# A fused attention, MLP and gated-MLP layer: wk in column quarters, a new order at the ends of units, the last tile in four pieces

**Trace summary.** How to read it: one execution, slowest core, us unless ns; L and a number is a source line. 1 busy time by engine, 2 the same in 40 slices (tenths; PEclk the granted TensorE clock), 3 DMA queues, 4 the chain that set the end, 5 groups by cost and what they waited for, 6 DMA issues and landing times.

```text
span 1451.7 us, 18718 instructions; the slowest of 8 cores (1445.9 to 1451.7 us)
## 1 busy us (share of the span) xinstructions
PE 1401.3 (97%) x7076; PEld 659.0 (45%) x7076; DVE 559.2 (39%) x1018; ACT 421.8 (29%) x734; POOL 188.5 (13%) x100
## 2 busy tenths in 40 slices
PE   3899999999999999999999999999999999999997
PEld 1444444445454444444444444544444444444443
DVE  4755544345761112112112565652222222223566
ACT  2523434331584221221221444541111011101224
POOL 0432121113746000000010112200000000000000
PEclk9999999999999999999999999999999999999999
DMA  9332111055715733033020112250002100100112
GB/s 212 111 73 74 44 44 30 1 94 140 202 30 97 122 58 58 1 59 58 0 88 0 44 48 66 91 166 24 0 22 95 58 1 1 58 1 1 58 59 116
DMA packets 16216, 90.99 MB, mean 63 GB/s; under 512 B 2048, under 2 KB 2176, under 8 KB 13440
## 3 DMA queue, kind: packets, MB, share of 16 engines
q1 hardware_dynamic: 13824, 62.53, 13.1%
q0 software_dynamic: 2304, 27.26, 11.3%
HBM read 108.66 MB, written 8.39 MB: 81 GB/s over the span
## 4 chain that ended last, share of the span: by engine, by line
PE 90%; DVE 5%; issue 2%; ACT 1%; DMA 1%; DVEq 0%; SPq 0%; ACTq 0%
PE P L838 26%; PE P L1040 21%; PE P L809 15%; PE P L366 9%; PE P L419 6%; PE P L946 3%; PE P L744 3%; PE P L603 1%; PE P L1006 1%; DMA xsA<-xkv 1%; PE P L401 1%; PE P L313 1%; DVE ln L202 1%; ACT qn L456 1%; DVE ln L203 1%
## 5 line engine op out<-in xcount | busy, mean ns | idle before, releaser
L838 PE MATMUL P<-S,GB 128*128 128x512 bf16 x1776 | 389.5, 379 | 0.0
L1040 PE MATMUL P<-T,S 128*128 128x512 bf16 x1408 | 305.7, 379 | 0.0
L845 DVE TENSOR_TENSOR R<-R,P 128x1024 f32<-128x1024 f32 x111 | 135.5, 1220 | 386.8 <-PE P L838 386.8
L838 PEld LDWEIGHTS P<-S,GB 128*128 128x128 bf16 x1776 | 173.8, 98 | 209.2
L809 PE MATMUL P<-T,S 128*128 128x512 bf16 x1024 | 225.3, 379 | 0.0
L1040 PEld LDWEIGHTS P<-T,S 128*128 128x128 bf16 x1408 | 137.7, 98 | 165.9
L366 PE MATMUL P<-S,HT 128*128 128x512 bf16 x704 | 161.9, 384 | 1.2 <-ACT Ering L406 1.2
L821 ACT ACTIVATE GB<-P,pv 128x512 bf16<-128x512 f32 x128 | 86.1, 686 | 252.1 <-PE P L809 252.1
L1050 ACT ACTIVATE sl<-P 128x512 bf16<-128x512 f32 x88 | 52.5, 596 | 364.2 <-PE P L1040 358.2
L809 PEld LDWEIGHTS P<-T,S 128*128 128x128 bf16 x1024 | 100.0, 98 | 120.5
L1053 DVE SCALAR_TENSOR_TENSOR GB<-sl,P 128x512 bf16<-128x512 bf16 x88 | 60.5, 688 | 210.9 <-PE P L1040 210.3
(11 more groups left out here) (111 smaller groups left out, 980.3 us busy)
## 6 DMA issues: line engine op xcount, KB each, us to landing
S<-wff POOLq DMA_DIRECT2D x8, 2048.0 KB, 16.1
xsA<-xkv SPq DMA_DIRECT2D x16, 512.0 KB, 7.0
xsB<-xkv SPq DMA_DIRECT2D x16, 512.0 KB, 3.8
R<-xkv SPq DMA_DIRECT2D x16, 512.0 KB, 13.3
xsD<-xkv SPq DMA_DIRECT2D x16, 512.0 KB, 4.0
y<-R SPq DMA_DIRECT2D x15, 512.0 KB, 2.6
S<-wgT SPq DMA_DIRECT2D x3, 2048.0 KB, 10.2
S<-wuT SPq DMA_DIRECT2D x3, 2048.0 KB, 8.7
```

Of the source, the lines that this page charges most:

```text
L838: tk = p.pe(lambda e, hc=hc, hf=hf: e.matmul(P[pr][:, hf * 512:(hf + 1) * 512], gb[:, hc * 512 + tile * 128:hc * 512 + tile * 128 + 128], ...
L845: t_R[i] = p.ve(lambda e: e.tensor_tensor(rrow(i), rrow(i), P[pr][:, :], ALU.add), tk, t_R[i])
L1040: tk = p.pe(lambda e, c=c, hc=hc, b=b, sw=sw: e.matmul(bank(b), S[sw][:, c * 1024 + hc * 128:c * 1024 + hc * 128 + 128], T[:, c * 2048 + t ...
```

**Starting point.**

- median of 3 executions: 1453.32 us (lowest 1453.13)
- the profiled execution: 1453.23 us, span 1451.7 us
- spans of the cores: 1445.9 to 1451.7 us
- TensorE busy: 1401.3 us, 97%
- VectorE, ScalarE, GpSimd busy: 559.2, 421.8, 188.5 us
- TensorE on the chain that ended last: 90%

**Task.**

```python
def layer_norm(x, g, b):
    ...
    return (x - mu) * jax.lax.rsqrt(var + EPS) * g + b

def linear_attn(q, k, v):
    scale = DH ** (-0.25)
    q = jax.nn.softmax(q * scale, axis=-1)
    k = jax.nn.softmax(k * scale, axis=-2)
    context = jnp.einsum('bhnd,bhne->bhde', k, v)
    return jnp.einsum('bhnd,bhde->bhne', q, context)

# attention block, x is (4, 4096, 1024), 4 heads of 256
h = layer_norm(x, ln1_g, ln1_b)
q, k, v = h @ wq, h @ wk, h @ wv            # each split in heads
r = x + linear_attn(q, k, v) @ wo + bo
h = layer_norm(r, ln2_g, ln2_b)
r = r + gelu(h @ w_ff1 + b_ff1) @ w_ff2 + b_ff2
x = _layernorm(x + (r @ w_d + b_d))
# gated MLP, hidden 3072, integer weights scaled by 1/127
x = _layernorm(x + (silu(x @ wg) * (x @ wu)) @ wdown)
```

**Modification.** Five things. wk is stored on the host in four quarters of 256 columns; the first four tiles are projected a quarter at a time, and the later K matmuls read two quarters and write two 256-column parts of a bank. The start is emitted anew: pv and cb go by ScalarE's DMA queue, the x tiles 0 to 3 are asked for at once, and GpSimd instead of VectorE normalises them. In tiles 16 to 27 the maximum and exponentials of q are emitted ahead of the remaining transposes' evictions and of the context pass. In the w_d drain the Newton steps of tiles 14 and 15 come behind the gated products. The last tile is made in four pieces of 256 columns and stored over two queues in parts of 640 and 384 columns.

```diff
-        if j < 8:
-            load_x(j + 8)
-        elif 8 <= j < 10:
+        if 4 <= j < 10:
             load_x(j + 8)
...
-    def proj(i, pr, w, wt):
+    def proj(i, pr, w, wt, split=False):
...
+            out = P[pr][:, hf * 512:(hf + 1) * 512]
+            if split:
+                out = out.rearrange("p (q n) -> p q n", q=2)
...
-    wk_ap = lambda c, hf: S[0][:, hf * 4096 + c * 512:hf * 4096 + c * 512 + 512]
+    wk4 = S[0][:, :].rearrange("p (q c n) -> p q c n", q=4, c=8)
+    wk_ap = lambda c, hf: wk4[:, 2 * hf:2 * hf + 2, c, :]
...
-    def K_half(i, hf):
+    def K_quarter(i, q):
...
+        out = bank(b)[:, 0:256]
         for c in range(8):
             tk = p.pe(lambda e, c=c: e.matmul(
-                bank(b), ht[:, c * 512 + i * 128:c * 512 + i * 128 + 128], wk_ap(c, hf),
+                out, ht[:, c * 512 + i * 128:c * 512 + i * 128 + 128], wk4[:, q, c, :],
                 start=(c == 0), stop=(c == 7)),
-                t_ht[i][c // 2], t_wk[2 * hf + c // 4], free[b], sig=(c == 7))
+                t_ht[i][c // 2], t_wk[q], free[b], sig=(c == 7))
...
+    def norm_pool(j):
+
+        t, mu, rs = t_ln[j]
+        t_xn[j] = p.gp(lambda e: e.tensor_scalar(xh(j), xs(j), mu, rs,
+                                                 ALU.subtract, ALU.mult), t)
+
+    for j in range(4):
+        load_x(j)
+    load_wk(0)
+    load_wk(1)
+    load_x(4, t_wk[0])
+    load_x(5, t_wk[1])
+    A1(0)
+    norm_pool(0)
+    A1(1)
+    norm_pool(1)
+    load_wk(2, t_wk[0])
+    load_x(6, t_wk[2])
+    T_tile(0)
+    A1(2)
+    norm_pool(2)
+    T_tile(1)
+    K_quarter(0, 0)
+    A1(3)
+    norm_pool(3)
+    load_wk(3, t_wk[1])
+    load_x(7, t_wk[2])
+    for j in range(8, 12):
+        load_x(j, t_wk[3])
     t_one = p.dma("sync", "ones", ones[:, :], pv_d[:, 66:194])
+    T_tile(2)
+    K_quarter(1, 0)
+    K_quarter(0, 1)
+    T_tile(3)
     A1(4)
+    K_quarter(2, 0)
+    K_quarter(1, 1)
     A1(5)
     A2(4)
+    K_quarter(3, 0)
+    K_quarter(2, 1)
+    K_quarter(0, 2)
+    T_tile(4)
+    A1(6)
+    A2(5)
+    K_quarter(3, 1)
+    for i in range(1, 4):
+        K_quarter(i, 2)
+    T_tile(5)
     for i in range(4):
-        K_half(i, 1)
+        K_quarter(i, 3)
         acc_add(i)
-        if i >= 2:
-            T_tile(i + 2)
-        A(i)
+        if i >= 1:
+            A2(i + 5)
+            A1(i + 6)
...
+        if own:
+            if i > 16:
+                Q_tr(i - 1)
+            if last:
+                T_fill(u + 1, 0)
+            tk = Q_mm(i, 1)
+            Q_max(i, 1, tk)
+            if last:
+                T_fill(u + 1, 1)
+            Q_exp(i, 1)
+            if last:
+                T_fill(u + 1, 2)
+            G_pass(g - 1, c, 2)
+            A(i)
+            if last:
+                T_fill(u + 1, 3)
+            Q_norm(i)
+            G_add(g - 1, c, 2)
+            continue
...
-        t_l3[i] = rstd_dve(*ln_stats(rrow(i), t_u[i]))
+        t_l3[i] = ln_stats(rrow(i), t_u[i])
+        if i < 14:
+            t_l3[i] = rstd_dve(*t_l3[i])
...
-        if 3 <= s < 19:
+        if 3 <= s < 17:
             x3_act(s - 3)
...
             U0(2 * (s - 16))
             U0(2 * (s - 16) + 1)
+            if s in (17, 18):
+                t_l3[s - 3] = rstd_dve(*t_l3[s - 3])
+                x3_act(s - 3)
...
-        for hf in range(2):
-            b = 2 * pr + hf
+        for k in range(4):
+            b = 4 + k
+            ob = bank(b)[:, 0:256]
...
+        out[0] = p.dma("sync", "y", y_d[i * 128:(i + 1) * 128, 384:1024],
+                       rrow(i)[:, 384:1024], tv)
+        out[1] = p.dma("scalar", "y2", y_d[i * 128:(i + 1) * 128, 0:384],
+                       rrow(i)[:, 0:384], ta)
```

More of the change, by code:

```diff
@@ L176, in build_nc @@
     iv = at("iv", 16, F32, oM + 1472)
+    l4 = at("l4", 24, F32, oM + 1344)
     ones = at("ones", 128, F32, oM + 1536)
@@ L255, in load_x @@
             prev = t_xn[j - 8]
+            assert prev is not None
         elif j >= 18:
@@ L365, in proj @@
             ws += wt if n == 0 else []
-            tk = p.pe(lambda e, c=c, hf=hf: e.matmul(
-                P[pr][:, hf * 512:(hf + 1) * 512],
-                ht[:, c * 512 + t * 128:c * 512 + t * 128 + 128],
+            out = P[pr][:, hf * 512:(hf + 1) * 512]
+            if split:
+                out = out.rearrange("p (q n) -> p q n", q=2)
+            tk = p.pe(lambda e, c=c, hf=hf, out=out: e.matmul(
+                out, ht[:, c * 512 + t * 128:c * 512 + t * 128 + 128],
                 w(c, hf), start=(c == 0), stop=(c == 7)), *ws, sig=(n == 15))
@@ L380, in K @@
     def K(i, pr):
-        tk = proj(i, pr, wk_ap, t_wk)
+        tk = proj(i, pr, wk_ap, t_wk, split=True)
         g2 = t_g[i // 8 - 2][7] if i >= 16 else None
@@ L394, in acc_add @@
         t_accs[i] = t_acc[0]
-    def K_half(i, hf):
-        b = (2 * i + hf) % 6
+    def K_quarter(i, q):
+        b = kq[0] % 6
+        kq[0] += 1
         ht = HT[0]
+        out = bank(b)[:, 0:256]
         for c in range(8):
             tk = p.pe(lambda e, c=c: e.matmul(
-                bank(b), ht[:, c * 512 + i * 128:c * 512 + i * 128 + 128], wk_ap(c, hf),
+                out, ht[:, c * 512 + i * 128:c * 512 + i * 128 + 128], wk4[:, q, c, :],
                 start=(c == 0), stop=(c == 7)),
-                t_ht[i][c // 2], t_wk[2 * hf + c // 4], free[b], sig=(c == 7))
+                t_ht[i][c // 2], t_wk[q], free[b], sig=(c == 7))
         t_htfree[0] = tk
-        t_E[i] = p.se(lambda e: e.activation(er(i)[:, hf * 512:(hf + 1) * 512], bank(b),
+        t_E[i] = p.se(lambda e: e.activation(er(i)[:, q * 256:(q + 1) * 256], out,
                                              AF.Exp, scale=0.25), tk)
         free[b] = t_E[i]
+    kq = [0]
     def G_pass(g, c, bk):
@@ L444, in Q_mm, with Q_max, Q_exp, Q_norm @@
         return proj(i, pr, wx_ap(1), [t_wq])
-    def Q_soft(i, pr, tk, middle):
+    t_qm = [None] * 32
+    t_qe = [None] * 32
+    def Q_max(i, pr, tk):
+        o = 16 * (i % 2)
+        t = p.ve(lambda e: e.tensor_reduce(
+            qs[:, o:o + 4], P[pr][:, :].rearrange("p (h d) -> p h d", h=4), AX.X, ALU.max), tk)
+        t_qm[i] = p.ve(lambda e: e.tensor_scalar(qs[:, o + 4:o + 8], qs[:, o:o + 4], -0.25,
+                                                 None, ALU.mult), t)
+    def Q_exp(i, pr):
         s = i % 2
         o = 16 * s
-        ps = P[pr]
         q = qn[:, s * 1024:(s + 1) * 1024]
[L451 to L454, removed]
         for h in range(4):
             te = p.se(lambda e, h=h: e.activation(
-                q[:, h * 256:(h + 1) * 256], ps[:, h * 256:(h + 1) * 256], AF.Exp,
+                q[:, h * 256:(h + 1) * 256], P[pr][:, h * 256:(h + 1) * 256], AF.Exp,
                 bias=qs[:, o + 4 + h:o + 5 + h], scale=0.25,
-                accum_out=qs[:, o + 8 + h:o + 9 + h]), t, t_qsl[s])
+                accum_out=qs[:, o + 8 + h:o + 9 + h]), t_qm[i], t_qsl[s])
         free[2 * pr] = free[2 * pr + 1] = te
-        middle()
-        t = p.ve(lambda e: e.reciprocal(qs[:, o + 12:o + 16], qs[:, o + 8:o + 12]), te)
+        t_qe[i] = te
+    def Q_norm(i):
+        s = i % 2
+        o = 16 * s
+        q = qn[:, s * 1024:(s + 1) * 1024]
+        t = p.ve(lambda e: e.reciprocal(qs[:, o + 12:o + 16], qs[:, o + 8:o + 12]), t_qe[i])
         for h in range(4):
@@ L483, in Q_tr @@
         free[b] = t_QT[i0]
[L486 to L489, removed]
+    t_pv = p.dma("scalar", "pv", pv[:, :], pv_d[:, 0:66])
+    t_cb = p.dma("scalar", "cb", cb[:, :], cb_d[:, :])
+    p.se(lambda e: e.activation(ln[:, 191:192], pcol(CEPS, 0), AF.Ln), t_pv)
     t_wk = []
-    for k in range(4):
-        t_wk.append(p.dma("gpsimd", "wk%d" % k, S[0][:, k * 2048:(k + 1) * 2048],
-                          wk_d[:, k * 2048:(k + 1) * 2048], t_wk[k - 2] if k >= 2 else None))
@@ L494, in build_nc, with load_wk @@
-    for j, after in ((2, t_wk[0]), (3, t_wk[0]), (4, t_wk[2]), (5, t_wk[2]),
-                     (6, t_wk[3]), (7, t_x[4])):
-        load_x(j, after)
-    t_one = p.dma("sync", "ones", ones[:, :], pv_d[:, 66:194])
[L498 to L504, removed]
+    def load_wk(q, *toks):
+        t_wk.append(p.dma("gpsimd", "wk%d" % q, S[0][:, q * 2048:(q + 1) * 2048],
+                          wk_d[:, q * 2048:(q + 1) * 2048], *toks))
@@ L505, in build_nc @@
+    A1(3)
[4 more added lines that the diff above has]
+        load_x(j, t_wk[3])
+    t_one = p.dma("sync", "ones", ones[:, :], pv_d[:, 66:194])
+    T_tile(2)
+    K_quarter(1, 0)
+    K_quarter(0, 1)
+    T_tile(3)
     A1(4)
-    K_half(3, 0)
+    K_quarter(2, 0)
+    K_quarter(1, 1)
     A1(5)
     A2(4)
+    K_quarter(3, 0)
[7 more added lines that the diff above has]
+        K_quarter(i, 2)
@@ L526, in build_nc @@
             T_tile(i + 2)
-        if own and i > 16 and not last:
-            Q_tr(i - 1)
+        if own:
[17 more added lines that the diff above has]
+            continue
         if last and g > 0:
@@ L531, in build_nc @@
             T_fill(u + 1, 1)
```

(49 more changed lines are left out.)

**Effect.** Change in run time: -1.2%.

The changed kernel takes 1435.94 us (median of four executions, lowest 1434.99) against 1453.68 us for the kernel before: a ratio of 0.9877, with a 95% interval of 0.9857 to 0.9896. That is 17.7 us or 1.2% less time, where 24 us less were forecast.

A forecast was written before the change was run, and what follows sets the result against it. TensorE, busy 97% of the span, was taken to bound the kernel, so only its idle or slowed time could be won. Gains of 13 + 10 + 2.5 = 25 us, less 1 for slippage, gave 1429 us, range 1420 to 1440.

The forecast's parts named there:

- the start: Before K of tile 7: reordered loads, GpSimd normalisations and quarters of wk bring that tile from 65.66 to near 52 us; gain 13 us.
- the ends of the units: After each unit's last tile: q's maximum and exponentials ahead of the evictions remove 7.5 us of waits and slower matmuls; gain 10 us.
- The drain: In the w_d drain: tile 15's Newton chain behind the products frees them, but the last transpose waits for it; gain 2.5 us.
- the end: Last tile, VectorE late: four pieces cost about 0.5 us more, the split store gives as much back; zero.
- slippage: Allowance of 1 us taken off the 25 us sum of the gains.
- The term's 3 us for slowed matmuls: Behind the unit-end waits: matmuls run at the lower clock, 4.82 against 3.62 us, about 3 us in all with the third place.
- The way to a slower kernel: K's 448 matmuls, in two pieces of 256 columns, might each take 65 ns longer: 29 us, a time of 1457 us.

**Why the prediction was right in its time and wrong in two of its terms.**

The kernel became 17.7 us faster, from 1453.68 to 1435.94 us, because two idle stretches of TensorE were shortened: the start, worth 8.6 us (with the old start put back the kernel took 1444.5 us), and the ends of the units, worth about 10 us (with the maximum and exponentials of q put back behind the evictions it took 1446.3 us). The drain gave nothing (with its old order back the kernel took 1434.9 us) and the end lost about half a microsecond. The forecast was 1429 us with a range of 1420 to 1440, from terms of 13 (start), 10 (unit ends), 2.5 (drain) and 0 us (end), less 1 us for slippage. No errors cancelled: one term came out as forecast, and the others all fell short, by 3.5 to 4.4 us at the start, 3 to 4 us in the drain and some 0.5 us at the end. The range was wide enough for that.

**The ends of the units: right.** The step was that q's normalisation is late by 2.5 us after the last tile of each unit, since its maximum stood in VectorE's queue behind an eviction that couldn't run before the context pass had ended; forecast 10 us, measured 10.6 us in the stretch that holds them, or 9.7 us core by core. The term's 3 us for slowed matmuls was read from the slowest core, which gained 11 us; three cores of the kernel before had no slowed matmuls there and gained 8 us. The three waits of 7.5 us in all vanished from the trace, and came back as 7.5 us when only VectorE's and ScalarE's emission order was put back, with TensorE's order left new. That shows the mechanism, and that TensorE's new order alone gives none of it.

**The start: right in kind, sized at 13 us, measured 9.5.** The sum was: wk complete near 30 us, then 4 us of products on the last quarter, then 18 us to K of tile 7 at 52 us (11 us of K and the rest VectorE's statistics). By the medians of the cores, products on the last quarter began at 36.4 us, took 3.5 us, and K of tile 7 began 16.8 us later, at 56.7 us. So the step that failed is the first: TensorE came to the last quarter 6 us late. The last quarter did land late, at 32.3 to 34.2 us (when the products on the third quarter were made to wait for it, the kernel took 1439.4 us), because it was issued at 25.5 us by GpSimd's queue, behind normalisations of 3.8 us each. But that is not what held TensorE back: it never waited for wk. What it waited for were the tiles, first GpSimd's normalisations (the longest of those waits 2.75 and 2.24 us, behind 13.2 us until the first transpose), then VectorE's normalisation of tile 4 (1.1 us). I had taken GpSimd for free and wk for the limit. With those normalisations on VectorE, where one takes 0.81 us, the last quarter is asked for at 18.9 us in place of 25.5, yet its products begin only 1.8 us sooner, and the kernel takes 1434.1 us, 1.8 us less. So GpSimd accounts for about half of the missing 3.5 us. The other half was not isolated; four of the eight cores then wait about 1 us for an x tile. Of what was won, the quarters in place of halves account for about 3 us.

The stretch from K of tile 4 to K of tile 7 lasts 16.8 us on every core now; before, it lasted 14.8 us on three cores and 16.2 to 16.5 us, with slowed matmuls, on the others. It holds some 12 us of matmuls and transposes, and its waits for ScalarE and VectorE (1.08, 1.53 and 1.57 us) are what the next change could win.

The Trainium skill, page "GPSIMD Engine Reference", section 4.1 (Engine selection), advises VectorE for elementwise work and calls GpSimd's one-input operations roughly line-rate. Here one normalisation of 128x1024 from float32 to bfloat16 takes 3.8 us on GpSimd (the transposes that wait for two of them start 3.8 us apart too) and 0.81 us on VectorE, a factor of 4.7: the advice agrees with the run, the remark on one-input operations does not, for this operation with its two per-partition operands and the change of type.

**The drain: wrong.** The step was that the last transposes would wait for tile 15's Newton steps and no more, for a gain of 2.5 us. They waited 3.08 us, for ScalarE's copy of tile 14's transposes. That copy had its input 5 us earlier (the transposes of tile 14 started at 945.4 us and take 0.6 us), but it was emitted behind the two activations of tile 15, which wait for the Newton steps until 948.9 us; so it ran at 951.4 us, and the transposes at 952.6 us. In the kernel before, an up product waited 3.18 us; the change exchanged one wait for another of the same length. Putting the drain back alone left the time at 1434.9 us, against 1435.9. Emitting the copy first took it to 1431.4 us, 4.5 us less. I had followed VectorE's queue to its end and not ScalarE's behind it.

The wait shrank by 1.75 us, and one before it, of 0.66 us for tile 13's copy, gave way to one of 0.17 us. These 2.2 us are the whole gain on the two cores that had kept the full clock: from the MLP's start to the last tile they took 1011.8 us and take 1009.5 now. The rest is the clock. On the six other cores this stretch took 1013.2 to 1014.6 us, and takes 1009.5 us on every core now. On the slowest of them the first gate matmuls behind the 3.08 us wait ran with a granted clock of 0.66 in the windows from 950 to 960 us, a mixture of the 2.4 GHz level and the 1.2 GHz level; after the 1.33 us wait it was 1.00 on all eight cores. The weight loads of the slow matmuls stand 0.43 us apart, those at full clock 0.216 us:

```profile
955.09 0.15 PEld L1104 LDWEIGHTS P<-T,S 128*128 128x128 bf16 x1 [0.28 <-issue]
955.52 0.15 PEld L1104 LDWEIGHTS P<-T,S 128*128 128x128 bf16 x1 [0.28 <-issue]
```

The page "TensorE: Matmul & The Clock Gate" of the Trainium skill, section "Wait — 56ns, not 53.3ns?", gives 426.7 ns from start to start for 512 columns at the low level and 215.7 ns at the high one; the trace agrees with both.

**The end: right in kind, half a microsecond off.** The step was that VectorE, not TensorE, is late there, so that four pieces cost about 0.5 us and the store over two queues gives it back. The chain from the first addition to the aggregate grew from 2.97 to 3.60 us as forecast. The stretch from the last tile's first matmul to the end grew by 0.3 us taken core by core, or 0.5 us by the medians of its two ends, so the split store gave back 0.3 us at most. That is a reading of the two traces; no run had the end put back alone.

**The way to a slower kernel: did not occur.** It was that K's 448 matmuls in two pieces of 256 columns take 65 ns longer each. A K tile at full clock takes 3.62 us for its 16 matmuls either way, and the stretch with 23 of the 28 such tiles takes 342.3 us with two pieces and, in the kernel with the old start, with one.

**What to carry to other kernels.**

Where engines work through queues in order, follow every operation that a change moves into each queue that it passes: the wait that goes from one engine may come back whole from the queue of the next, and the order of two instructions there can decide what the change is worth (here a drain that gave nothing gave 4.5 us with one more line moved). An operation whose input comes late belongs behind those whose input is already there, which is what gave 10 us at the unit ends and what was missed in the drain. An engine that looks idle is not free: what it computes may take longer there (3.8 us for 0.81 us) and delays the loads that it issues (by 6.6 us). And a load that lands late is the limit only where the trace shows somebody waiting for it.

**What the runs showed of the hardware that was not expected.**

- One normalisation of 128x1024 float32 to bfloat16 took 3.8 us on GpSimd and 0.81 us on VectorE, though GpSimd's addition of two operands of that size takes only 2.16 us.
- Equal waits of TensorE at one place were not followed by the same clock on all cores of one run. Behind the wait of 3.08 us six of eight cores ran slower for a time (the slowest at a mean granted clock of 0.66 over 10 us) and two at 1.00; behind 1.33 us at the same place all eight ran at 1.00. Behind a wait of 2.52 us in the kernel before, five of eight cores ran 16 matmuls in 4.82 to 5.30 us and three at full clock; behind the next wait of 2.52 us, near 229 us, all eight took 3.62 us, so on the slowest core:

```profile
180.48 4.82 PE L366 MATMUL P<-S,HT 128*128 128x512 bf16 x16
...
228.93 0.61 PE L475 MATMUL P<-cb,qn 128*128 128x128 bf16 x8 [2.52 <-DVE qn L464]
229.38 3.62 PE L366 MATMUL P<-S,HT 128*128 128x512 bf16 x16
```

- Writing 512 columns as two pieces of 256 from two places of wk cost nothing measurable: 342.3 us for a stretch with 23 such tiles, with and without the split.
